# Constants first, tile 0's second norm ahead of tile 1's first, rotary weights loaded later, and new orders on all engines

### What does this kernel compute?

```python
# embedding
x = word_emb[input_ids] + pos_emb[position_ids] + type_emb[token_type_ids]
x_hat = (x - mean) * jax.lax.rsqrt(var + EPS)              # then * gamma + beta
# layer 0, attention with random features
q = heads(x @ Wq.T + bq); k = heads(x @ Wk.T + bk); v = heads(x @ Wv.T + bv)
qp = softmax_kernel(q, proj, is_query=True)
kp = softmax_kernel(k, proj, is_query=False)
d_inv = 1.0 / jnp.einsum('bhnm,bhm->bhn', qp, k_sum)
context = jnp.einsum('bhnm,bhnd->bhmd', kp, v)
out = jnp.einsum('bhmd,bhnm,bhn->bhnd', context, qp, d_inv)
h = out @ Wo.T + bo;  y = jax.nn.relu(h @ Wfc.T + bfc)
# layer 0, feed-forward: the two nearest of 32 prototypes
h = jnp.einsum('nri,ni->nr', B[idx], xf)
y = jnp.einsum('nor,nr->no', A[idx], h) + bias[idx]
# layer 1, attention
Q = _rope(Q); K = _rope(K)
scores = jnp.where(causal[None, None], Q K^T / sqrt(d_k), -jnp.inf)
out = softmax(scores) V @ Wo
# layer 1, feed-forward with ternary weights
h = jax.nn.relu(jnp.einsum('bsd,fd->bsf', x, Wq1) + b1)
out = jnp.einsum('bsf,df->bsd', h, Wq2) + b2
```

### What was edited?

The list of every engine is replaced, and so are the numbers of matmuls on zeros; no piece is added, removed or altered. VectorE's `zi` goes from behind tile 0's `Pag` to the very front, and tile 0's `Pst` and `Pag` go ahead of tile 1's `Est` and of `zp1`. GpSimd's first `Prs` goes ahead of tile 1's `Ers`. `lR` goes behind tile 0's `qT`; `yr3` stands ahead of tile 1's `qhi`. TensorE does tile 0's `fQ` ahead of its `v`. The first matmuls on zeros go from 98 to 82. Further on the same pieces stand in other orders of neighbours. The diff, cut in the lists to their first lines:

```diff
@@ -57,72 +57,72 @@
 
 ORDER = {
     "SP": """
-        lR qT PT lW1 qT qp lW2 PT qp qT PT qp qT hgT rT3 PT qp qT rT1 rT2 hgT onT rT3 qp PT qT rT2 rT1 hgT onT PT rT3 qp qT rT2 rT1 hgT onT rT3 qp PT
-        qT rT1 rT2 hgT roT onT st rT3 PT qp qT rT2 rT1 hgT roT onT rT3 MT PT qp qT rT2 rT1 hgT st roT onT rT3 st PT MT qp qT rT2 rT1 hgT roT onT rT3
...
+        qT lR PT lW1 qT qp lW2 PT qp qT PT qp qT hgT rT3 PT qp qT rT2 rT1 hgT onT rT3 PT qp qT rT2 rT1 hgT onT rT3 PT qp qT rT1 rT2 hgT onT rT3 PT qp
+        qT rT1 rT2 hgT onT roT st rT3 PT qp qT rT1 rT2 hgT roT onT rT3 MT PT qp qT st rT2 rT1 hgT onT roT st rT3 PT MT qp qT rT1 rT2 hgT roT onT rT3
...
     """,
     "POOL": """
-        g g e2 Ers esc eh e2 g Ers Prs esc eh g Prs e2 Plo Ers esc eh e2 g Ers qel esc Prs eh e2 g Plo us g Ers Frs esc qel e2 Prs dist eh g gsl hgl
-        Plo uq1 uq2 Rrs Frs qel Prs uq3 dist rot Ers rl hgl gsl uq4 esc g e2 Plo Rrs qel Frs eh Ers rot dist rl Prs gsl hgl onl e2 Plo esc eh qel Rrs
-        Frs g Ers rot dist rl Prs gsl Mrs hgl e2 onl Plo esc Ers Rrs qel Frs bb eh e2 rot dist rl Prs Mrs gsl hgl g Plo onl qel Rrs esc Frs g eh Ers
...
+        g g e2 Ers esc eh e2 Prs g Ers esc eh g Prs e2 Ers Plo esc eh e2 g qel Ers Prs g us esc e2 Plo g eh Ers Frs esc qel Prs e2 dist eh g gsl hgl
+        Plo uq1 uq2 Rrs qel Frs Prs uq3 dist rot Ers rl gsl hgl uq4 g Plo esc Rrs e2 eh Frs qel g rot dist rl Ers Prs gsl hgl onl e2 esc Plo Rrs qel
+        Frs Ers eh e2 rot dist rl esc gsl hgl Mrs onl eh Prs Plo bb Rrs Ers qel Frs Prs esc e2 rot dist rl gsl hgl g Mrs onl Plo Rrs eh qel Frs g rot
...
         Mrs bb Mrs bb
     """,
     "DVE": """
-        Est Eag Est Eag zp1 Pst Pag zi zp4 zp3 PV Pst zp2 Pag zo1 qlo Est Eag diag zo2 zf1 qmx Est qb Eag qd Pst qlo kmx Pag kmr kb kd diag zo3 zf2
-        zr3 Est ctl qmx Pst qb Eag od on qd oV kmx hP Fst Fag Pag kmr zr1 kb Fxn kd zm zf3 FT nd2 top zt Est tix Eag qlo gap Pst gt hg ctl zth od Pag
-        on ws hgTb diag oV qmx qb qd hF hP Rst Fst Rag kmx Fag Rxn zr2 kmr zq1 kb Fxn RT kd FT qlo rs1 nd2 rs2 top rc tix zq2 gap ctl gt ws hg od on
...
+        zi Est Eag Pst Pag Est zp1 zp4 zp3 PV Eag qlo Pst Pag zp2 zo1 Est Eag qmx diag qb qd kmx Est Pst zo2 kmr zf1 Eag Pag kb qlo kd zm zo3 zf2 zr3
+        qmx ctl diag od qb on qd Est oV kmx Eag hP Fst Fag kmr zr1 kb kd Fxn zf3 Pst Pag FT zt nd2 top qlo Est tix gap Eag Pst gt hg ctl zth od ws on
+        Pag hgTb diag oV qmx qb qd hF hP Rst Fst Rag kmx Fag Rxn zq1 kmr zr2 Fxn kb RT kd FT qlo rc nd2 rs1 top rs2 zq2 tix gap ctl gt ws hg od on zq3
...
     """,
     "ACT": """
-        Exn yp1 yp2 yp3 Exn Pxn Pe qhi Pxn Phi sq yf1 va Exn yf2 qhi qe1 qe2 Exn sq yo ke yf3 Pxn kp Phi yr3 yr1 cth oe qe1 qe2 Exn va ym1 Fhi ke xsq
-        kp qhi near ym2 tpf sec Pxn cth gsh hgh Phi sq yr2 hgTa oe qe2 qhi va qe1 ym3 Rhi Fhi xsq ke kp Pxn near sq tpf cth sec rh1 va hgh rh3 rh2 Phi
-        gsh rT2a Exn rT1a oe qe1 vr qe2 Rhi ex1 ex2 ke Fhi xsq kp qhi near rh1 rh2 cth oh tpf sec rh3 gsh sq hgh Pxn Exn onh va Phi qe1 vr re qe2 Rhi
...
+        Exn yp3 yp1 yp2 Pxn Pe Exn qhi Pxn Phi sq Exn yf1 qe2 qe1 yr3 qhi va yf3 yo yf2 ke kp Exn Pxn cth sq yr1 Phi va oe qe2 Exn qe1 ym1 ke Fhi xsq
+        kp qhi near ym2 tpf sec Pxn cth gsh Phi hgh sq hgTa oe yr2 qe1 qe2 va qhi Rhi xsq Fhi ke kp ym3 near sq cth sec tpf rh1 gsh rh3 hgh Pxn va rh2
+        Phi oe rT2a rT1a Exn qe1 vr qe2 Rhi ex1 ex2 xsq ke Fhi kp qhi near oh rh1 rh3 cth rh2 tpf sec gsh Exn hgh va sq onh Pxn qe1 vr re qe2 Phi Rhi
...
     """,
     "PE": """
-        Ptr qk xo1 v xo2 fQ qk fK kmxT kbc v fQ ctx o ont fK of kmxT kbc Ftr qk prt v ctx fh xt o hgTp ont fQ y of fK qk kmxT Rtr kbc Ftr rqk prt v
-        ctx fh o ont rT2p rT1p fQ s1 of y rv fK s2 Rtr kmxT kbc rqk Ftr qk prt ctx pvx fh o v pvT fQ s1 rv rot_ y of fK wo s2 Rtr kmxT kbc rqk Ftr qk
...
+        Ptr qk fQ v xo1 fK xo2 kmxT qk kbc fQ ctx o v ont fK of kmxT kbc v Ftr qk prt ctx fh xt o hgTp ont fQ y of fK qk v kmxT Rtr kbc Ftr rqk prt
+        ctx fh o ont rT2p rT1p fQ s1 of y rv fK s2 Rtr kmxT kbc rqk Ftr qk prt pvx ctx fh pvT o v fQ s1 rot_ rv y of fK wo s2 Rtr kmxT kbc rqk Ftr qk
...
     """,
 }
 
@@ -136,11 +136,11 @@
 
 WARM = {
     "qk": {0: 3},
-    "fQ": {0: 5},
-    "kmxT": {0: 4},
-    "ctx": {0: 7},
-    "ont": {0: 4, 2: 3},
-    "Ftr": {0: 2},
+    "fQ": {0: 14, 1: 8},
+    "Ftr": {0: 5},
+    "prt": {0: 1},
+    "ctx": {2: 2},
+    "ont": {2: 3},
     "Rtr": {15: 1},
     "Mtr": {14: 2},
     "m1": {15: 1},
@@ -2000,7 +2000,7 @@
                     last.then_inc(m2_ok, 1)
                     issued["m2"] = t + 1
 
-            warm_up(98)
+            warm_up(82)
             for op, t in due("PE"):
                 step(op, t)
```

More of the change, by code:

```diff
@@ L64 @@
+        qT rT1 rT2 hgT onT roT st rT3 PT qp qT rT1 rT2 hgT roT onT rT3 MT PT qp qT st rT2 rT1 hgT onT roT st rT3 PT MT qp qT rT1 rT2 hgT roT onT rT3
+        PT st MT qp qT rT1 rT2 hgT onT roT rT3 PT MT qp st qT rT2 rT1 hgT onT roT rT3 PT qp MT st qT rT2 rT1 hgT roT onT st rT3 MT PT qp qT rT1 rT2
+        hgT roT onT rT3 PT MT qp st qT rT2 rT1 hgT roT rT3 st MT qp rT2 rT1 hgT roT rT3 MT st MT rT3 st st st st st st
     """,
     "POOL": """
-        g g e2 Ers esc eh e2 g Ers Prs esc eh g Prs e2 Plo Ers esc eh e2 g Ers qel esc Prs eh e2 g Plo us g Ers Frs esc qel e2 Prs dist eh g gsl hgl
@@ L67 @@
-        Plo uq1 uq2 Rrs Frs qel Prs uq3 dist rot Ers rl hgl gsl uq4 esc g e2 Plo Rrs qel Frs eh Ers rot dist rl Prs gsl hgl onl e2 Plo esc eh qel Rrs
-        Frs g Ers rot dist rl Prs gsl Mrs hgl e2 onl Plo esc Ers Rrs qel Frs bb eh e2 rot dist rl Prs Mrs gsl hgl g Plo onl qel Rrs esc Frs g eh Ers
-        rot dist rl Mrs e2 gsl hgl Prs rol onl g esc Plo Rrs bb eh qel Frs g rot dist rl Prs gsl hgl Ers Mrs rol onl bb Mlo esc e2 Plo Rrs eh Ers Frs
-        qel Mrs rot esc dist rl gsl e2 hgl Prs eh rol bb onl Ers g Plo Rrs bb qel e2 Frs Mlo Prs esc rot eh dist rl Ers gsl rol Mrs hgl esc e2 onl eh
@@ L71 @@
-        Plo g Rrs bb Mlo Prs Frs qel Ers dist rot rl hgl gsl Plo onl Mrs rol bb Rrs esc Frs qel Prs e2 Mlo dist rot rl eh hgl Plo gsl Mrs onl rol Ers
-        qel Mlo Rrs Frs rot dist rl gsl Mrs hgl rol esc Prs bb onl Rrs qel eh Plo Frs Mrs Mlo rot Prs dist rl gsl hgl onl Mlo rol Plo qel Rrs bb Frs
-        rot dist rl Mrs hgl gsl rol Mlo Rrs qel Frs bb rot dist rl bb gsl Mrs hgl rol Rrs Frs Mlo Mrs dist rot rl Mlo hgl gsl Rrs bb bb rot rl Mrs bb
+        g g e2 Ers esc eh e2 Prs g Ers esc eh g Prs e2 Ers Plo esc eh e2 g qel Ers Prs g us esc e2 Plo g eh Ers Frs esc qel Prs e2 dist eh g gsl hgl
@@ new lines @@
+        Plo uq1 uq2 Rrs qel Frs Prs uq3 dist rot Ers rl gsl hgl uq4 g Plo esc Rrs e2 eh Frs qel g rot dist rl Ers Prs gsl hgl onl e2 esc Plo Rrs qel
+        Frs Ers eh e2 rot dist rl esc gsl hgl Mrs onl eh Prs Plo bb Rrs Ers qel Frs Prs esc e2 rot dist rl gsl hgl g Mrs onl Plo Rrs eh qel Frs g rot
+        dist Ers rl Prs hgl gsl e2 rol onl esc Mrs g Plo Rrs bb qel eh Frs bb g rot dist rl Ers hgl gsl Prs rol Mrs onl esc e2 eh Mlo Rrs Plo qel Ers
+        Frs esc rot e2 dist Mrs rl eh hgl gsl rol Ers onl bb g Prs Rrs Plo e2 Mlo Frs esc qel eh rot Mrs dist rl Ers bb gsl hgl Prs rol Mlo onl e2 Plo
@@ L74 @@
+        esc g Rrs Frs Prs qel eh dist rot rl hgl gsl rol onl Plo Ers bb Mrs esc e2 Rrs qel Frs Mlo Prs rot dist Ers rl gsl hgl onl rol Mrs bb Plo Rrs
+        qel Mlo Frs eh esc bb eh rot dist rl Prs gsl hgl rol Mrs onl qel Rrs Mlo Plo Frs rot dist rl bb Prs hgl gsl Mrs rol onl Mlo Rrs Plo qel Frs
+        Mrs bb rot dist rl gsl hgl rol bb qel Rrs Mlo Frs rot dist rl Mrs gsl hgl bb Mlo rol Rrs Frs Mrs dist rot rl gsl hgl Mlo Rrs rot rl Mrs bb bb
         Mrs bb Mrs bb
@@ new lines @@
+        qmx ctl diag od qb on qd Est oV kmx Eag hP Fst Fag kmr zr1 kb kd Fxn zf3 Pst Pag FT zt nd2 top qlo Est tix gap Eag Pst gt hg ctl zth od ws on
+        Pag hgTb diag oV qmx qb qd hF hP Rst Fst Rag kmx Fag Rxn zq1 kmr zr2 Fxn kb RT kd FT qlo rc nd2 rs1 top rs2 zq2 tix gap ctl gt ws hg od on zq3
+        rT2b rT1b diag qmx oV qb ngm qd hF Rst Rag hP Fst Rxn kmx Est Fag kmr RT Eag kb Fxn kd Pst rs2 rc FT rs1 Pag nd2 top qlo zq4 tix gap ctl gt hg
+        ws od rd on ro qmx diag qb qd ngm rV Est hF Rst hP Rag kmx Rxn hR Fst Eag Fag kmr RT Mst kb Fxn kd rc rs2 rs1 FT Mag Pst nd2 top qlo Est gap
@@ new lines @@
+        tix Pag gt ctl hg rd diag od ro on ws qmx qb qd ngm rV Eag hF Rst Rag kmx hP Rxn hR Fst kmr Fag RT Mst Pst Fxn kb Pag kd rc rs2 FT rs1 nd2 top
+        qlo zrm MV Est tix gap gt hg Mag rd diag ro ws ctl qmx ml1 qb ml2 od qd on ngm rV hF Rst Rag kmx hR hP Rxn Fst Fag kmr RT Eag kb Pst Fxn kd
+        rs1 rc FT Mst Mag rs2 nd2 top MV Pag tix qlo gap gt rd hg diag ctl ro ws qmx od on ml1 qb ml2 qd ob ngm hF Rst Rag Est hP Rxn kmx hR RT Fst
+        kmr Fag Mst Eag Pst Fxn kb rs1 kd rs2 FT rc nd2 Pag top qlo tix MV gap Mag gt hg ctl rd ro diag ws ml1 ml2 od qmx on qb ngm qd hF ob Rst Est
@@ new lines @@
```

(40 more changed lines are left out.)

14 lines of the change are left out of this document (8 added, 6 removed).

### What does the profiler show before the change?

How to read it: one execution, slowest core, us unless ns; L and a number is a source line. 1 busy time by engine, 2 the same in 40 slices (tenths; PEclk the granted TensorE clock), 3 DMA queues, 4 the chain that set the end, 5 groups by cost and what they waited for, 6 DMA issues and landing times.

```text
span 460.2 us, 13906 instructions
## 1 busy us (share of the span) xinstructions
PE 394.3 (86%) x4995; PEld 273.2 (59%) x4995; DVE 367.6 (80%) x969; ACT 258.2 (56%) x573; POOL 284.7 (62%) x399
## 2 busy tenths in 40 slices
...
GB/s 139 186 296 203 139 91 14 70 84 70 109 112 111 115 138 100 117 138 96 128 120 128 119 99 113 93 130 98 116 101 113 115 118 88 101 26 24 13 14 34
...
## 3 DMA queue, kind: packets, MB, share of 16 engines
...
## 4 chain that ended last, share of the span: by engine, by line
PE 42%; issue 17%; DVE 15%; DMA 10%; POOL 10%; ACT 3%; SPq 1%; POOLq 0%; DVEq 0%; ACTq 0%
PE PS L1403 14%; PE PS L1980 5%; PE PS L1998 3%; PE PS L1602 3%; DMA rT<-split 3%; DMA rTm<-split 3%; PE PS L1901 3%; DVE split L1063 2%; DMA qkT<-qs 2%; DMA row_qk<-in_bqk 1%; POOL split L683 1%; PE PS L1465 1%; PE PS L1471 1%; PE PS L1743 1%; PE PS L1886 1%
## 5 line engine op out<-in xcount | busy, mean ns | idle before, releaser
L1063 DVE TENSOR_REDUCE split<-PS 128x16 f16<-128x2048 f32 x16 | 36.7, 2296 | 7.6 <-PE PS L1471 7.6
L680 POOL TENSOR_TENSOR stage_f<-stage_f 128x512 f32<-128x512 f32 x16 | 21.1, 1322 | 24.0 <-DVE stage_f L1044 9.7
L1143 ACT ACTIVATE xTR<-PS 128x256 f16<-128x256 f32 x16 | 6.1, 384 | 46.6 <-PE PS L1781 46.6
L1980 PE MATMUL PS<-xTM,w1q 128*128 128x128 f16 x512 | 31.4, 219 | 0.0
L1980 PEld LDWEIGHTS PS<-xTM,w1q 128*128 128x128 f16 x512 | 28.6, 98 | 3.6 <-issue 3.6
L654 POOL TENSOR_TENSOR qe<-qef,qe 128x704 f16<-128x704 f32 x16 | 25.3, 1583 | 5.6 <-issue 3.0
L1743 PE MATMUL PS<-faT_hi,hgT 128*128 128x256 f16 x128 | 25.1, 284 | 0.9 <-DMA hgT<-hgs 0.8
L1403 PE MATMUL PS<-wqkT_hi,xTP 128*128 128x512 f16 x64 | 24.2, 421 | 1.6 <-DVE xTP L884 1.5
L1403 PE MATMUL PS<-rwqk_hi,xTR 128*128 128x512 f16 x64 | 25.2, 438 | 0.3
L673 POOL TENSOR_TENSOR rstdR<-rstdR,consts 128x1 f32<-128x1 f32 x16 | 8.9, 554 | 25.3 <-DVE rstdR L1023 25.2
L669 POOL TENSOR_TENSOR hgs<-hg,hgs 128x512 f16<-128x512 f32 x16 | 18.5, 1158 | 9.1 <-ACT hgs L1143 8.9
...
## 6 DMA issues: line engine op xcount, KB each, us to landing
...
rT<-split SPq DMA_TRANSPOSE x26, 3.2
```

What stands on the lines that cost most here:

```text
L680: g.tensor_tensor(rot[:, :, :].rearrange("p h d -> p (h d)"), rc[:, :], rs[:, :], ALU.add).then_inc(rot_ok, 1)
L1063: v.tensor_reduce(slots(SLOT - DH)[:, 0:H, DH - 1].rearrange("p (c j) -> p j c", j=4), PS[:, BANK["s1"]:BANK["s1"] + 4, :].rearrange("p j ...
L1143: return a.activation(dst, src, ACT.Copy)
L1980: last = pe.matmul(PS[:, BANK["m1"] + f // 4, f % 4 * P:(f % 4 + 1) * P], w1q[:, n % KC, f * P:(f + 1) * P], xT["M"][:, n, :], start=False ...
```

### How fast was the old version?

| | |
|---|---|
| median of 3 runs | 464.42 us (461.9 to 467.76) |
| profiled execution | 462.23 us, span 460.2 us |
| mean granted TensorE clock | 0.948 |
| TensorE matmul busy | 394.3 us, 86% |
| VectorE busy | 367.6 us, 80% |
| GpSimd busy | 284.7 us, 62% |
| ScalarE busy | 258.2 us, 56% |
| chain that ended last | PE 42%, issue 17%, DVE 15%, DMA 10%, POOL 10%, ACT 3% |

### What did the forecast say?

From 100 us on, nearly full VectorE and TensorE were taken to set the tiles' pace. A start 5 us shorter, less 1 us for displaced setup work, left 4 us off 464.42 us: 460.5 us, between 453.5 and 467.

### What happened to the run time?

The kernel now needs 0.64% more time.

The changed kernel takes 462.13 us (median of 42 runs, 457.62 to 468.05), the kernel before 461.69 us (median of 42 runs, 453.54 to 467.76). The ratio is 1.0064, 95% interval 1.0041 to 1.0087: slower by 0.64%, about 3 us. The forecast was 460.5 us beside the 464.42 us then known of the kernel before, 0.8% faster.

The account below looks back on a forecast made before the run.

Parts of the forecast that it names:

- Step 1: Start of the kernel: tile 0's chain gets 5 us shorter, 3.1 us of it from VectorE's constants going first.
- the two terms of 1 us: Start: about 1 us from tile 0's query-half transfer with rotary loads behind it, 1 us from dropping seven keep-warm matmuls.
- Step 2: From start to end: the 5 us earlier start shifts everything, less 1 us for setup work pushed between tiles; 4 us remain.
- Step 3: Steady part: the many small exchanges of neighbouring pieces can cost or bring as much; no size was given.
- The far side named in the forecast: Early weight split waits for later rotary loads, TensorE's clock drops, waits in every tile: 475 us; slower by over 2%, 0.07.

### Why was the prediction wrong?

**The main cause.** The forecast gain didn't come, and the kernel comes out 0.64% slower by the ratio (0.1% by the medians of all runs), because its new order for GpSimd puts, for tiles 2 and 4, the power of the rotary norm (0.55 us) ahead of the low part of the query features of tiles 4 and 6 (1.5 us). With nothing but these two pairs of neighbours put back, the kernel took 458.31 us where the changed one beside it took 463.88 us, and 0.9974 (0.9920 to 1.0028) of before where the changed one took 1.0066. With nothing but these two pairs exchanged, the kernel before took 1.0109 (1.0035 to 1.0183) of itself. The pairs cost in two ways. GpSimd waits for VectorE's statistics with ready work behind the wait, and VectorE's normalising of tiles 2 and 4, which comes right behind the power, runs beside the 1.5 us operation and is held until that ends: 1.53 and 1.55 us in place of 0.40 and 0.41 us. The Trainium skill (GPSIMD Engine Reference, section Specifications) says that GpSimd's interfaces to the on-chip memory are shared with VectorE, with contention for VectorE instructions in a two-port mode or with two inputs there. The trace agrees that there is contention, 0.40 us alone and 1.53 us beside GpSimd, for an instruction with one input tensor; in which mode it ran the trace doesn't show.

The holds make up about 2 us of the 5.6 us. For tile 2 the traces of the two kernels side by side show where more goes: the norm ended 1.4 us later and the score maximum (VectorE's reduction over the rotary attention's scores) came 3.0 us later, and between them TensorE, after it had been busy for 2.99 us of 5 in place of 4.20, ran at a granted clock of 0.58 in place of 1.00. Over twelve runs of each the mean granted clock was 0.941 with the change and 0.949 with the pairs back. An estimate from the 3.5 us for each 0.01 of clock that the last section gives puts about 3 us on that. But the clock is not tied to these pairs alone. Between 118 and 190 us it was 0.98 in two traces with the old order there, 0.90 to 0.93 in four with the changed one and 0.91 in the kernel before with only the pairs exchanged; it came back only to 0.93 and 0.95 in two traces with the pairs put back, and it was 0.93 with the old pairs too, in the kernel that only has its constants first and fewer warm-up matmuls. So the lower clock goes with the loss, and the trace shows it behind the held norm; that it always follows from these waits wasn't shown. The exchange in the kernel before costs in part by another way, a later DMA transpose behind the late query features, that the changed kernel doesn't have.

What the rest of the change is worth stays open. With the pairs put back the ratio to before was 1.0024 and 0.9974 on two chips, no difference; by the medians of all runs the kernel was 5.7 and 6.8 us quicker than before there. The same exchange for tile 10, and the other orders behind 190 us, weren't tested one by one.

**Step 1: the start brings 5 us, of which 3.1 us because the memsets leave the chain. Wrong in its cause.** They stood on the chain of the trace, but a second chain of almost the same length ran beside it: gather, tile 1's embedding norm, tile 0's norm on GpSimd, ScalarE's normalising at 23.49 us. With the constants first and 82 warm-up matmuls (matmuls on zeros) in place of 98 as the only change, that normalising began at 23.72 us, VectorE's correction of the transpose came 0.8 us earlier and not 3.1 us, and the first query transpose was issued at 30.50 us, where it had been 30.24 us. The warm-up matmuls ended 3.0 us earlier, and tile 0's transpose could not yet start: TensorE stood idle for 3.3 us, then ran tile 0's products at a granted clock of 0.60 (1.00 before), six of them in 2.72 us where they had taken 1.46 us. The whole new start did bring 4.2 us at this point (26.02 us). Its trace shows why: tile 0's norm, now ahead of tile 1's on GpSimd, began at 18.39 us there in place of 22.54 us. Of the two terms of 1 us, the quicker transfer of tile 0's query halves came to 0.4 us (4.04 us from its issue to the first feature product, 4.42 us before). The seven keep-warm matmuls ahead of tile 0's first context product, 2.91 us, are gone, but that product began only 1.2 us earlier (44.33 and 45.51 us), since what stood ahead of them came later, as step 2 tells. The terms add up to 5.45 us, rounded to 5. The size was near the 4.2 us; the cause given for its main term was not the one.

**Step 2: 5 us at the start arrive as 4 us. Wrong.** Of 4.2 us about 0.5 us was left at the end of the start. Tile 0's residual after its first attention came at 52.4 to 55.1 us in six profiled executions with the new start (mean 54.1 us), and at 53.7 to 55.6 us in three with the old one (mean 54.5 us); tile 0's rotary maximum at 95.5 and 96.0 us in the mean. The trace shows what took the lead's place: TensorE does tile 0's context product behind tile 1's query product and tile 1's first feature product, in both orders. Tile 1's input was sent to its transpose at 33.02 us, 31.71 us before, and lay ready only at 37.35 us; tile 1's query halves went out at 40.54 us, 38.56 us before. An earlier tile 0 ends in front of a later tile 1. The forecast took 1 us off, for setup work, and didn't ask what tile 0 would wait for next.

**Step 3: the many small exchanges in the steady part can cost or bring as much, so they count as zero. Wrong, and this decided the outcome.** Two of them cost 5.6 us, the difference between 463.88 and 458.31 us. From tile 1's to tile 4's score maximum the changed kernel needed 73.0 us where the kernel before needed 65.9 us, and the three other profiled executions with this order between 118 and 190 us 69.7 to 70.1 us. With the old order there, on the new start, it was 66.2 us. The forecast gave no reason for zero and named no pair of pieces that had changed places.

**What held.** That VectorE and TensorE are nearly full from 100 us on, and that the change would stay within 2%. The forecast of 460.5 us is only 1.6 us off the measured 462.13 us, by luck: it was reached by taking 4 us off a kernel that three runs put at 464.42 us, and 42 runs put at 461.69 us. The far side named in the forecast, 475 us from the early split of the rotary weights and a lower clock, didn't come; "the new order adds waits in every tile" was its true part, in a few tiles.
